# Patch embedding over 128 rows and unrolled, a longer lag in the norm phase, and the experts' mask moved into free rows of a weight matrix

### What is the reference?

```python
h = conv(x, pe_w, stride 4) + pe_b              # 16 pixels -> 64 channels
t = layernorm(h, pe_nb, pe_ng)                  # patch embedding
...                                             # two window-attention blocks, text tokens
h = h + attention(layernorm(h), Wq, bq, Wk, bk, Wv, bv)
xf = layernorm(h)
idx = argmax(xf @ router_w.T + router_b)
hid = relu(xf @ W1[idx] + b1[idx])              # 64 -> 16, of the token's own expert
h = h + relu(hid @ W2[idx] + b2[idx])
```

### Which lines change?

Embedding: four pieces lie one under another on 128 partitions (they were side by side on 32), and each is multiplied by a 128x128 weight that is zero outside the 32 rows of its piece. The loop over pieces is written out. Norm phase: on ScalarE the square of a piece comes ahead of the logarithm of the piece before, and the exponential is one step later; the logarithm's buffers are four. Global phase: the mask's numbers are put into rows 64 to 95 of the low-part weight `w1l`, which were zero, and the one-hot into the same rows of a new operand `xm`, whose rows 0 to 63 are a copy of the high part of the input made by GpSimd. The third product is gone, and 384 columns become 352 in the expert arrays.

```diff
# patch embedding
-                nc.tensor.matmul(xc[k][:, 0:UTOK], peT[:, :], XN[0:32, bass.ds(u * UTOK, UTOK)], start=True, stop=True).then_inc(pe_xc, 1)
+                nc.tensor.matmul(xc[k][:, 0:UTOK], peT[:, 128 * k:128 * k + 128], XN[:, UTOK * four:UTOK * four + UTOK], start=True, stop=True).then_inc(pe_xc, 1)
...
-            with engine.Fori(2, UNITS // DEPTH) as i:
-                for k in range(DEPTH):
-                    step(i * DEPTH + k, k)
-            for s in range(UNITS, UNITS + LAG):
-                step(s, s)
+            for s in range(UNITS + LAG):
+                if s == DEPTH:
+                    before_second()
+                step(s, s, s // DEPTH)
# setup: the block weights
-            v.tensor_copy(keep["peT"][:, :], ps[1][0:32, 0:128])
+            for r in range(4):
+                rows = slice(32 * r, 32 * r + 32)
+                v.tensor_copy(keep["peT"][rows, 128 * r:128 * r + 128], ps[1][rows, 0:128])
# norm phase, ScalarE
-            for s in range(PIECES + 1):
-                if s >= 1:
-                    logarithm(s - 1)
+            for s in range(PIECES + 2):
                 if s < PIECES:
                     squares(s)
-                if s >= 1:
-                    inverse(s - 1)
+                if 1 <= s <= PIECES:
+                    logarithm(s - 1)
+                if s >= 2:
+                    inverse(s - 2)
# global phase, TensorE
                     if c == 0:
                         after(pe, dve_ohm, n + 1)
+                        after(pe, pool_xm, n + 2)
...
-                    o = (ps_a, ps_b)[c % 2][:, 0:QP]
+                    o = (ps_a, ps_b)[c % 2][:, 0:QC]
                     mm(o, w1h[:, 128 * c:128 * c + 128], xhl[:, :], start=True, stop=False)
-                    mm(o, w1l[:, 128 * c:128 * c + 128], xhl[:, :], start=False, stop=False)
-                    mm(o, big[:, 128 * c:128 * c + 128], ohm[:, :], start=False, stop=True).then_inc(pe_hid, 1)
+                    mm(o, w1l[:, 128 * c:128 * c + 128], xm[:, :], start=False, stop=True).then_inc(pe_hid, 1)
# the four fw2 products, the fb2 products and the copies behind them: QP (384) becomes QC (352)
# global phase, GpSimd
+            def high_again(n):
+                after(pool, act_xhl, n)
+                nc.gpsimd.tensor_tensor(xm[0:CH, :], xhl[0:CH, :].bitcast(fp32), one[:, :].to_broadcast([CH, QC]), ALU.mult).then_inc(pool_xm, 1)
...
                         rows_of_y(n, there, j, QP)
+                    high_again(n)
                     residual(n, here, j)
```

More of the change, by code:

```diff
@@ L20 @@
     ("headmask", 128, 4), ("ones32", 98, 32), ("winmask", 128, 196),
-    ("pe_w", 128, 32), ("pe_b", 128, 1), ("pe_g", 128, 1), ("pe_nb", 128, 1),
+    ("pe_w", 128, 128), ("pe_b", 128, 1), ("pe_g", 128, 1), ("pe_nb", 128, 1),
     *[(f"{n}{l}", r, c) for l in range(2) for n, r, c in (
@@ L114, in lay_out @@
     twice = lambda v: np.concatenate([v, v]).reshape(128, -1)
-    p["pe_w"] = diag2(f("L0_tok_pe_w").reshape(CH, 16))
+    p["pe_w"] = np.tile(diag2(f("L0_tok_pe_w").reshape(CH, 16)), (1, 4))
     p["pe_b"], p["pe_g"], p["pe_nb"] = twice(f("L0_tok_pe_b")), twice(f("L0_tok_pe_ng")), twice(f("L0_tok_pe_nb"))
@@ L163, in lay_out @@
     a = np.asarray(x).reshape(PAIRS, 2, SIDE, 4, SIDE, 4).transpose(1, 3, 5, 0, 2, 4)
-    patches = np.ascontiguousarray(windows_first(a)).reshape(32, UNITS * UTOK)
+    patches = windows_first(a).reshape(32, UNITS // 4, 4, UTOK).transpose(2, 0, 1, 3).reshape(128, UNITS // 4 * UTOK)
+    patches = np.ascontiguousarray(patches)
     text = np.ascontiguousarray(np.broadcast_to(np.asarray(inp["x_txt"]).reshape(1, IMG * TXT), (64, IMG * TXT)))
@@ L191, in program @@
             sb(early, "winbias", 4 * 392)
-            sb(early, "peT", 128, rows=32)
+            sb(early, "peT", 4 * 128)
             sb(early, "peb", 1)
@@ L221, in setup_phase @@
     with ExitStack() as ctx:
-        loaded, pe_done, dve_one = (ctx.enter_context(nc.semaphore("set_" + n)) for n in ("loaded", "pe_done", "dve_one"))
+        loaded, pe_done, dve_one, zeroed = (ctx.enter_context(nc.semaphore("set_" + n)) for n in ("loaded", "pe_done", "dve_one", "zeroed"))
         ps = [ctx.enter_context(nc.psum_tensor(f"set_ps{i}", [128, 512], fp32)) for i in range(5)]
@@ L233, in _ @@
             sp.dma_start(keep["WG"][:, :], packed[:, 0:wide]).then_inc(loaded, 16)
-            first, n_cols = STRIPS * UTOK, UNITS * UTOK
-            sp.dma_start(keep["XN"][0:32, 0:first], patches[:, 0:first]).then_inc(arrived[0], 16)
-            sp.dma_start(keep["XN"][0:32, first:n_cols], patches[:, first:n_cols]).then_inc(arrived[1], 16)
+            first, n_cols = UTOK, UNITS // 4 * UTOK
+            sp.dma_start(keep["XN"][:, 0:first], patches[:, 0:first]).then_inc(arrived[0], 16)
+            sp.dma_start(keep["XN"][:, first:n_cols], patches[:, first:n_cols]).then_inc(arrived[1], 16)
         @block.tensor
@@ L247, in _ @@
                     mm(ps[0][:, 4 + 8 * l + h:5 + 8 * l + h], w(f"w1{l}", 128 * h, 128 * h + 128), w(f"n2b{l}"), start=True, stop=True)
-            mm(ps[1][0:32, 0:128], w("pe_w"), w("center2"), start=True, stop=True)
+            mm(ps[1][:, 0:128], w("pe_w"), w("center2"), start=True, stop=True)
             mm(ps[2][0:64, 0:64], w("awq"), w("rot64"), start=True, stop=True)
@@ L262, in _ @@
             v.memset(keep["eps"][:, :], EPS)
+            v.memset(keep["peT"][:, :], 0.0).then_inc(zeroed, 1)
             dve.wait_ge(loaded, 32)
@@ L275, in _ @@
             v.tensor_copy(keep["peb"][:, :], ps[0][:, 0:1])
-            v.tensor_copy(keep["peT"][:, :], ps[1][0:32, 0:128])
+            dve.wait_ge(zeroed, 1)
+            for r in range(4):
+                rows = slice(32 * r, 32 * r + 32)
+                v.tensor_copy(keep["peT"][rows, 128 * r:128 * r + 128], ps[1][rows, 0:128])
             for l in range(2):
@@ L307, in embed_phase @@
     from contextlib import ExitStack
-    import concourse.bass as bass
     from concourse import mybir
@@ L327, in used, with steps, step, embed @@
         def used(engine, s, u):
-            if not isinstance(u, int) or u >= DEPTH:
+            if u >= DEPTH:
                 engine.wait_ge(s, u - DEPTH + 1)
-        def steps(engine, stages, before_loop=lambda: None):
-            def step(s, k):
+        def steps(engine, stages, before_second=lambda: None):
+            def step(s, k, four):
                 for lag, stage in stages:
-                    if not isinstance(s, int) or 0 <= s - lag < UNITS:
-                        stage(s - lag, (k - lag) % DEPTH)
-            for s in range(2 * DEPTH):
-                step(s, s)
-            before_loop()
-            with engine.Fori(2, UNITS // DEPTH) as i:
-                for k in range(DEPTH):
-                    step(i * DEPTH + k, k)
-            for s in range(UNITS, UNITS + LAG):
-                step(s, s)
+                    if 0 <= s - lag < UNITS:
+                        stage(s - lag, (k - lag) % DEPTH, four)
+            for s in range(UNITS + LAG):
+                if s == DEPTH:
+                    before_second()
+                step(s, s, s // DEPTH)
         @block.tensor
         def _(pe):
-            def embed(u, k):
+            def embed(u, k, four):
                 used(pe, dve_t, u)
-                nc.tensor.matmul(xc[k][:, 0:UTOK], peT[:, :], XN[0:32, bass.ds(u * UTOK, UTOK)], start=True, stop=True).then_inc(pe_xc, 1)
-            def variance(u, k):
+                nc.tensor.matmul(xc[k][:, 0:UTOK], peT[:, 128 * k:128 * k + 128], XN[:, UTOK * four:UTOK * four + UTOK], start=True, stop=True).then_inc(pe_xc, 1)
+            def variance(u, k, _):
                 pe.wait_ge(act_sq, u + 1)
@@ L362, in _, with squares @@
         def _(act):
-            def squares(u, k):
+            def squares(u, k, _):
                 act.wait_ge(pe_xc, u + 1)
@@ L366, in squares, with logarithm, inverse @@
                 nc.scalar.activation(sq[k][:, :], xc[k][:, 0:UTOK], ACT.Square, bias=peb[:, :]).then_inc(act_sq, 1)
-            def logarithm(u, k):
+            def logarithm(u, k, _):
                 act.wait_ge(pe_var, u + 1)
                 nc.scalar.activation(ln[k][:, :], var[k][:, 0:UTOK], ACT.Ln, bias=eps[:, :]).then_inc(act_ln, 1)
-            def inverse(u, k):
+            def inverse(u, k, _):
                 act.wait_ge(act_ln, u + 1)
@@ L381, in _, with normalised @@
         def _(dve):
-            def normalised(u, k):
+            def normalised(u, k, _):
                 dve.wait_ge(act_rs, u + 1)
@@ L385, in normalised, with gain @@
                 nc.vector.scalar_tensor_tensor(t[k][:, :], xc[k][:, 0:UTOK], peb[:, :], rs[k][:, :], ALU.add, ALU.mult).then_inc(dve_t, 1)
-            def gain(u, k):
+            def gain(u, k, _):
                 dve.wait_ge(dve_t, u + 1)
-                nc.vector.tensor_scalar(X[:, bass.ds(unit_at(u), UTOK)], t[k][:, :], w("pe_g"), w("pe_nb"), ALU.mult, ALU.add).then_inc(dve_x, 1)
```

(49 more changed lines are left out.)

### What did one profiled run look like?

One profiled execution on the slowest core, in us unless ns is written; L12 is line 12 of the kernel. 1 busy time (PEld: TensorE's weight loads), 2 busy tenths in 40 slices (PEclk: granted clock), 3 DMA queues, 4 the chain that ended last, 5 costly groups with the idle time before them and its releaser, 6 DMA issues.

```text
span 3781.3 us, 96068 instructions
## 1 busy us (share of the span) xinstructions
PE 3667.6 (97%) x30726; PEld 2390.8 (63%) x30726; DVE 2288.0 (61%) x5245; ACT 2352.9 (62%) x5391; POOL 824.7 (22%) x1358
## 2 busy tenths in 40 slices
PE   8799999999999999799999999999999999999998
PEld 3366666536666653367777777777677777677665
DVE  2377777537777752466666666666566666666663
ACT  3388888768888876555555555555555555555554
POOL 0166666426666640300000000000000000000000
PEclk9999999999999999899999999999999999999999
DMA  1000000000000000000000000000000000000000
GB/s 57 1 1 0 0 0 0 0 1 1 0 0 0 0 1 1 1 3 3 4 4 3 4 3 3 4 3 4 4 3 3 3 3 3 3 4 3 3 3 4
DMA packets 28211, 13.20 MB, mean 3 GB/s; under 512 B 27728, under 2 KB 27792, under 8 KB 27920
## 3 DMA queue, kind: packets, MB, share of 16 engines
q1 hardware_dynamic: 28112, 11.92, 1.3%
HBM read 5.42 MB, written 6.49 MB: 3 GB/s over the span
## 4 chain that ended last, share of the span: by engine, by line
PE 57%; DVE 1%; issue 0%; ACT 0%; DVEq 0%; ACTq 0%
PE gl_ps L1330 15%; PE gl_ps L1320 11%; PE gl_ps L1305 8%; PE gl_ps L1321 8%; PE gl_ps L1386 2%; PE gl_ps L1381 1%; PE gl_ps L1379 1%; PE gl_ps L1380 1%; PE gl_ps L1354 1%; PE gl_ps L1394 1%; PE gl_ps L1364 1%; PE gl_ps L1359 1%; PE gl_ps L1352 1%; PE gl_ps L1311 1%; PE gl_ps L1370 1%; PE gl_ps L1389 1%
## 5 line engine op out<-in xcount | busy, mean ns | idle before, releaser
L1554 DVE TENSOR_REDUCE gl_mp<-gl_ps 128x1 f32<-128x396 f32 x1728 | 944.7, 566 | 701.6 <-PE gl_ps L1305 694.9
L1459 ACT ACTIVATE gl_p<-gl_ps 128x352 f32<-128x352 f32 (+1 forms) x1800 | 823.0, 462 | 574.7 <-PE gl_ps L1321 531.5
L1320 PE MATMUL gl_ps<-gl_qh,yhl 128*128 128x352 f32 (+1 forms) x1800 | 708.5, 394 | 4.8 <-issue 3.1
L1330 PE MATMUL gl_ps<-gl_p,yn 128*64 128x352 f32 x3456 | 606.6, 472 | 0.0
L1321 PE MATMUL gl_ps<-gl_ql,yhl 128*128 128x352 f32 (+1 forms) x1800 | 582.5, 324 | 0.0
L1305 PE MATMUL gl_ps<-yhl,gl_qpre 128*128 128x396 f32 x1728 | 566.1, 349 | 3.0 <-DVE gl_mp L1554 2.3
L956 POOL TENSOR_TENSOR att_t<-att_t,att_m 128x392 f32<-128x392 f32 x512 | 429.6, 844 | 264.5 <-DVE att_m L871 263.0
L1320 PEld LDWEIGHTS gl_ps<-gl_qh,yhl 128*128 128x128 f32 (+1 forms) x1800 | 340.2, 189 | 228.3 <-issue 197.1
L1681 POOL COPY gl_xc<-XA 128x352 f32 (+1 forms) x72 | 34.7, 483 | 1743.2 <-PE gl_ps L1354 1743.2
L762 ACT ACTIVATE att_e<-att_t 128x392 f32<-128x392 f32 x512 | 268.7, 525 | 145.7 <-POOL att_t L956 137.7
L1330 PEld LDWEIGHTS gl_ps<-gl_p,yn 128*64 128x64 f32 x3456 | 209.6, 136 | 221.5 <-issue 161.6
(11 more groups left out here) (264 smaller groups left out, 5522.9 us busy)
## 6 DMA issues: line engine op xcount, KB each, us to landing
out<-gl_res SPq DMA_DIRECT2D x72, 64.0 KB, 1.7
WE<-packed SPq DMA_DIRECT2D x1, 2731.5 KB, 9.1
out<-gl_res SPq DMA_DIRECT2D x72, 24.0 KB, 1.4
XA<-patches SPq DMA_DIRECT2D x1, 1176.0 KB, 18.0
WG<-packed SPq DMA_DIRECT2D x1, 930.5 KB, 11.2
XA<-patches SPq DMA_DIRECT2D x1, 392.0 KB, 12.7
txt_tok<-text SPq DMA_DIRECT2D x1, 64.0 KB, 3.2
```

The costliest lines, as they stand in the source:

```text
L1320: mm(o, y[:, 128 * k:128 * k + r], qh[:, :], start=True, stop=False)
L1330: mm(ps_o[64 * (k % 2):64 * (k % 2) + 64, 0:QC], v, p[k % RING][0:r, :], start=k < 2, stop=k >= KT - 3).then_inc(pe_pv, 1)
L1459: a_(p[k % RING][0:r, :], ps_s[k % 2][0:r, 0:QC], ACT.Exp).then_inc(act_p, 1)
L1554: v.tensor_reduce(mp[:, k:k + 1], ps_m[k % 2][:, 0:NC], AXX, ALU.max).then_inc(dve_mx, 1)
```

### How long did it take before?

| what | before |
|---|---|
| time, median of 3 runs (lowest to highest) | 3781.9 us (3779.51 to 3786.48) |
| the profiled execution's own time | 3783.12 us |
| its span | 3781.3 us |
| PE (TensorE matmuls) busy | 3667.6 us, 97% |
| PEld (weight loads) busy | 2390.8 us, 63% |
| DVE (VectorE) busy | 2288.0 us, 61% |
| ACT (ScalarE) busy | 2352.9 us, 62% |
| POOL (GpSimd) busy | 824.7 us, 22% |
| embedding, start of the first matmul | 25.06 us |
| norm phase, first and last exponential | 1503.3 and 1565.1 us |

### Did it help?

Run time went down by 3.2%.

The changed kernel takes 3660.2 us (median of 4 runs, 3658.79 to 3663.27) against 3782.02 us before (4 runs): a ratio of 0.9679, with a 95% interval of 0.9667 to 0.9691.

| stretch | before, us | after, us | gain, us |
|---|---|---|---|
| start to the text phase's first transfer (setup and embedding) | 130.8 | 85.2 | 45.6 |
| from there to the last exponential of the window blocks | 1258.1 | 1253.1 | 5.0 |
| to the global phase's first maximum (norm phase in it) | 186.3 | 176.6 | 9.7 |
| to the end of the first chunk's weighted sums | 46.5 | 45.6 | 0.9 |
| 71 further chunks | 2136.7 | 2073.1 | 63.6 |

What follows compares the result with a forecast made beforehand. TensorE was taken to bound the global phase, busy 60.00 of 60.00 us. Gains of 62 (global phase), 45 (embedding) and 10 us (norm phase) sum to 117 us, giving 3666 us, range 3645 to 3702.

Steps and rivals of the forecast that it cites:

- 62 us in the global phase: Global phase: 50 us from the removed mask products plus 16 us from narrower arrays, with 62 of these 66 us counted.
- 45 us in the embedding: Embedding: about 1.65 us a piece in place of 3.2 over 32 pieces, 48 us, less 3 for start and setup.
- 10 us in the norm phase: Norm phase: a piece goes from 1.99 to about 1.65 us, 32 times 0.34, some 10 us.
- the mask's product: Global phase, hidden layer: each costs about 0.175 us; removing four in each of 72 chunks gives 50 us.
- the step from 384 to 352 columns: Global phase: a twelfth of eight remaining matmuls, about 0.11 us a chunk, and about as much from expert output products: 16 us.
- The step that failed: Global phase: with TensorE busy 60.00 of 60.00 us, four removed products a chunk save about 0.175 us each, 50 us.
- The expert output products: Global phase: narrower columns estimated to save about as much again as the hidden layer's 0.11 us a chunk.
- the 4 us that the prediction took off its 66 us: Global phase: of the 50 and 16 us, 66 us together, only 62 us were counted.
- The strongest way to end slower: Global phase: hidden layer waits for GpSimd's copy, or delayed residual copy holds up next chunk; 2 us a chunk, about 3810 us.
- a 32-row operand by itself keeps the pace at half: Embedding: 32 rows seen as the difference behind 1.56 us a product against 0.69; if pace stays halved, only about 15 us.
- the granted clock to be the same, 1.00: Embedding and norm phase before the change: both read as running at the same granted clock of 1.00.
- a ring of square, variance product and logarithm: Norm phase: these follow one another every 1.99 us; the new order opens the ring, leaving about 1.65 us, some 10 us.

### Why was the prediction right, and where its steps were off?

The prediction was 3666 us with a range of 3645 to 3702 us, and the kernel takes 3660.2 us. The forecast sum was 117 us, from 62 us in the global phase, 45 us in the embedding and 10 us in the norm phase; the traces show 63.6 us over 71 of the 72 chunks, 45.6 us and 9.7 us. The main cause of the outcome is work taken from TensorE in the global phase, where it has no gap (60.00 us busy of 60.00): 63.6 of the 124.3 us by which the two profiled executions differ. The second is the pace of the embedding, 45.6 us.

**The global phase: two terms that were off in opposite ways.** The prediction priced the mask's product at 0.175 us, four times in each of 72 chunks, 50 us, and the step from 384 to 352 columns in the remaining products at 16 us. With the mask's product alone put back, at 352 columns and without GpSimd's copy, the kernel took 3699.92 us. That run splits the gain the other way round, columns first, so that the columns of the mask's own product (a twelfth of 50 us, 4 us) go to the second term; so split, the prediction has 46 and 20 us. Measured, the product is worth 39.7 us, about 0.55 us a chunk. A slot of 0.16 to 0.17 us is there in the timeline each time, 0.65 us a chunk; about 0.1 us a chunk (0.12 us in the chunk shown) is given back by a new wait. With a shorter hidden layer, a product for the maxima of the scores arrives while VectorE still reduces the bank that it needs, and takes 0.48 us for two in place of 0.35 us. With that maximum moved one key tile ahead, the wait went away but the kernel took 3656.91 us, hardly less: 0.07 us of it came up again as a wait for ScalarE's relu. The step that failed is that each removed product gives back its slot in full: it rested on the share of time in which TensorE was busy before the change, and not on how close the waits behind it stood. The other term, the narrower arrays with the mask's product kept, is worth about 24 us against 20: 71 chunks took 2136.7 us before and 2112.6 us with the narrow arrays and the mask's product kept. The expert output products were guessed at about as much as the hidden layer's 0.11 us a chunk, and they shrank by about 0.19 us: from the weighted sums ahead of them to the next score product 2.95 us became 2.82 us, and the last product group 0.59 us became 0.53 us. The hidden layer's stretch, the mask's product in it, went from 4.08 to 3.89 us. The two errors, 6 us too much and 4 us too little, nearly cancel, and the 4 us that the prediction took off its 66 us cover the rest; that the sum came so close is in part luck.

**GpSimd's copy.** The strongest way to end slower, that the hidden layer waits for GpSimd's copy of the input, did not come: TensorE's weight loads waited for it once, for 1.4 us. The copy takes 0.77 us and starts 0.08 us behind the input, some 7 us ahead of its use.

**The embedding: right sum, half a reason.** The prediction said that TensorE ran at half pace there though it was never idle, that the 32-row operand was the difference, and that with 128 rows the pace of the norm phase would come, 1.65 us a piece. It came: 1.61 us. With 32 rows put back the kernel took 3708.22 us and the embedding its old 3.06 us a piece, and with the loop put back alone the embedding was only 1.4 us longer; so it is the operand. What failed is the reason, that a 32-row operand by itself keeps the pace at half. Three facts replace it. Twelve 32-row products one behind the other stayed at 1.32 us each, and the pieces behind them at 3.2 us (kernel 3723.16 us). The changed kernel's 128-row products started at 1.30 us each at 26.02 us, and from 31.36 us on took 0.65 us; the trace lists a rise of the granted clock to full at 31.33 us. And with twelve 128-row products put ahead of 32-row pieces, those pieces took 1.7 to 1.8 us to the end of the phase (kernel 3674.11 us; rise of the clock listed at 29.29 us). Products of 32 rows, alone or in turn with products of 128 rows, did not raise the pace in these runs, but in turn with products of 128 rows they held it once it was up. Of the 1.6 us per product before, 0.65 us is the work at full pace, 0.65 us the half pace, and 0.3 us the change between 32 and 128 rows. In the kernel before the weight load and the matmul of a product are recorded as starting together (both at 29.54 us); in the kernel after the load is recorded 0.3 us ahead (31.70 and 32.02 us). That the exposed load is the 0.3 us is read from these records and was not tested by itself.

The prediction took the granted clock to be the same, 1.00, in the embedding and the norm phase before. That reading was wrong: the clock column counts time ahead of the trace's first clock entry as 1.00, and in the kernel before that entry, a rise to full clock, is at 175.9 us. The products' starts give the level of the embedding: 1.30 us a 128-row product ahead of the rise in the changed kernel and 0.65 us behind it are the two levels, 1.2 and 2.4 GHz, and the embedding before, with 0.3 us more a product, ran at the lower one.

The Trainium skill, in "TensorE: Matmul & The Clock Gate", section "What's actually happening", says that the throttled state is the default and that activity releases it. The first part agrees with the trace (1.30 us a product at the start of the phase), and so does the second for the 128-row products of the changed kernel (rise at 31.33 us); in the kernel before TensorE was busy without a gap for over 100 us and stayed at half pace, which the sentence alone would not lead one to expect. The same page, section "Seeing it yourself", warns that clock events in traces have been unreliable. The entries listed here agree with the products' starts (31.33 and 31.36 us, 29.29 and 29.27 us); only the stretch ahead of the first entry is not covered.

**The norm phase.** The prediction saw a ring of square, variance product and logarithm that the new order opens, 1.99 to 1.65 us a piece. The trace shows 1.61 us, and the waits of the variance product's weight load for the square fell from 30.2 us to 0.6 us. From the first exponential to the last it is 12.0 us less, and some of that is given back by a first exponential that comes 1.7 us later behind the window blocks; the whole stretch gained 9.7 us. No run undid this part alone, so that the order and not the extra buffers did it is argued from the waits, not shown by a run.

**What the prediction left out.** 5.0 us came between embedding and norm phase, in code that the change doesn't touch, most of them in the text phase (47.3 to 42.8 us). By the view by stretches, first before, then after (a stretch and its length; busy us and records of TensorE's matmuls, weight loads, VectorE, ScalarE and GpSimd; granted clock):

```profile
130.80:178.10 47.30, 26.25 (x150) 15.74 (x154) 12.55 (x44) 11.54 (x16) 3.67 (x8) 1.00 0.01 2
85.20:128.00 42.80, 22.80 (x150) 13.37 (x154) 12.42 (x44) 11.54 (x16) 3.66 (x8) 0.60 0.01 2
```

The same 150 matmul records took TensorE 3.5 us less, and the wait for the text's transfer was 1.1 us shorter (3.3 to 2.2 us). The 1.00 before is again no record: 45.1 of these 47.3 us lie ahead of the first clock entry. In four other kernels with the same text phase it took 42.6 us at a granted clock of 0.64 (32 rows written out), 44.9 us at 0.56 (32 rows behind twelve 128-row products), 45.8 us at 0.54 (128 rows in the loop) and 46.2 us at 0.52 (32 rows behind twelve 32-row products). So the length of this phase goes with the share of it that the clock was at its upper level, and not with the embedding's pace; each is one execution, and no run set the clock by itself.

### What carries over to other kernels?

A product taken off an engine that is busy without a gap pays, but not by its whole slot: look at the waits that end shortly before the engine gets there, since the next one can take part of it back (here about 0.1 of 0.65 us a chunk), and removing it can show the one behind. When a matmul's slot is twice what another phase shows for the same columns, suspect the clock: see where the trace's first clock entry stands before trusting a column that reads 1.00, and test it by putting a few full-height products ahead. Several small-contraction pieces laid under one another on all partitions, with weights that are zero outside the piece's rows, cost no matmul time here (0.65 us a product against 0.85 us) and keep one shape.

### What did the runs show of the hardware that was not expected?

TensorE's pace depended on how a phase was entered. The same sequence of 32-row and 128-row products ran at 3.2 us a piece for a whole phase in one kernel and at 1.7 to 1.8 us for a whole phase in another, and the only difference ahead of it was twelve 128-row products, 9.8 us long. Twelve 32-row products in the same place, 15.8 us long, did not change the pace of the pieces. The granted clock's first rise is listed at 29.29 us in the one case and at 142.8 us, behind the embedding's last pieces, in the other. Next, 32-row products in turn with 128-row ones cost 0.2 us more each at full pace (0.85 against 0.65 us) and 0.3 us more at half pace (1.60 against 1.30 us) than products of one shape.
